# A chunked causal product: the product with V on 64-row chunks instead of 128-row tiles

## The chip, the cores and the metric

One core of a Trainium2 chip runs the whole program. The metric is the device time of one execution in microseconds (us); lower is better. The engines are TensorE (PE, with its weight loads shown apart as PEld), VectorE (DVE), ScalarE (ACT), GpSimd (POOL) and SyncE (SP, which issues the DMAs). Matrix products write to PSUM, which has eight banks of 128 partitions x 512 fp32 values.

## The reference

A transformer block on 16 sequences of 256 tokens with 256 channels. A modulated layer norm feeds an attention-like part with 16 heads of 128 channels; a second modulated norm feeds a mixture of 16 experts (6 taken per token) with a shared expert. The change touches the attention part alone. Cut to what matters:

```
q, k, v = (hs @ w.T + b).reshape(B, L, 16, 128)       # for each of the three
qn, kn  = l2norm(q), l2norm(k)
gv      = softplus(hs @ b_w.T + b_b)[..., None] * v
# chunks of c = 64 tokens, each by itself:
attn    = einsum('bnhid,bnhjd->bnhij', qn, kn)        # 64 x 64 per chunk and head
mask    = where(j <= i, exp(-0.1 * clip(j - i, 0)), 0)  # which is 1 where j <= i, else 0
out     = einsum('bnhij,bnhjd->bnhid', attn * mask, gv) * silu(hs @ og_w.T)
result  = out @ o_w.T + o_b
```

Chunks are independent: token i sees only the tokens j <= i of its own chunk of 64.

## The kernel before

The attention part works in 128 units. A unit is one tile of 128 tokens (two chunks) and one group of 4 heads; four units make a supertile pass (`i`, with `t` from 0 to 3), and the loop `for n in range(N + 2)` runs over units on every engine. The order of the work on each engine is written out by hand in this loop, and semaphores tie the engines together. Side tasks (norms, routing, turning of the next weights) are put into slots of the loop by `plan()`.

In step n TensorE does, in this order: the product for Q (`project`, six matrix instructions of 512 columns through `split_product`, L651; the split is into a high and a low part in fp32r), side tasks, the product for K, at t = 2 half of the output product, then `score(n - 1)`, the product for V, at t = 2 the other half of the output product, `attend(n - 1)`, `turn(n)` (eight transpositions, L847 and L852), side tasks, and at t = 1 the four products of the gate.

`score` (L866) makes, for each head and each chunk, a 64 x 64 block from the turned K and Q (fp32). The weights are 128 rows x 64 columns, and chunk c lands in partitions 64c to 64c+63 of bank `s_ps`, at the column of the block in a full 128 x 128 matrix: the blocks off the diagonal are not written. VectorE's `mask` (L1434) multiplies all 128 x 512 of `s_ps` by `causal`, a 128 x 128 matrix of ones and zeros which also zeroes the off-diagonal blocks, and writes `scores`. `attend` (L877) multiplies for each head the V tile (128 rows x 128 columns as weights) with the full 128 x 128 of `scores`, into bank `av_ps`:

```
for h in range(HG):
    at = slice(h * P, (h + 1) * P)
    mm = pe.matmul(av_ps[:, at], raw[V][(n - 1) % 2][:, at], scores[:, at], start=True, stop=True)
```

VectorE's `apply_gate` (L1449) multiplies `av_ps` by the gate into `gated` and signals `gated_done`; ScalarE's `hi_part` and VectorE's `lo_part` (L1457) split it for the output product. `score(n)` waits for `masked` of the unit before, because both use `s_ps`; `attend(n)` waits for `gated_done` of the unit before, because both use `av_ps`. An fp32 product shows as two matrix instructions in the records, each with a weight load of its own: L866 has 16 per unit for 8 calls, L877 has 8 per unit for 4 calls. A transposition shows as one.

The router's small products (L679) write 32-row strips of a bank from weights of 128 rows x 32 columns. After the 128 units the experts' part runs (`up`, `down`), in which the change has no line.

The constants are made once at the start by GpSimd (L574 to L584); TensorE and one step of VectorE wait for the semaphore `made`.

Of the kernel before, what the change touches and what calls it, by code (L numbers as in the profile page):

```python
# [6 lines left out]
ALU = mybir.AluOpType  # L7
# [3 lines left out]
P = 128  # L11
# [12 lines left out]
HG = 4  # L24
NG = NH // HG
CH = 64
# [12 lines left out]
Q, K, V, G, O = range(5)  # L39
# [7 lines left out]
def after(eng, sem, count):  # L47
    if count > 0:
        eng.wait_ge(sem, count)
# [6 lines left out]
def heads(ap):  # L56
    return ap.rearrange("p (h d) -> p h d", d=P)
# [77 lines left out]
def build(nc, x, q_w, q_b, k_w, k_b, v_w, v_b, b_w, b_b, og_w, o_w, o_b, gate_w, w13, w2, sw13, sw2, c, wmod, out):  # L135
    ctx = ExitStack()
    with ctx:
        sb = lambda name, shape, dt=FP32: ctx.enter_context(nc.sbuf_tensor(name, shape, dt))
# [15 lines left out]
        beta = sb("beta", [P, NT, NH])  # L154
        minus_half = sb("minus_half", [P, 2 * HG])
        primed = sb("primed", [P, 1])
        causal = sb("causal", [P, P])


        w_qkv = sb("w_qkv", [P, 2, 3, KC, 2, 512], F32R)  # L160
# [3 lines left out]
        raw = [[sb(f"{n}_sb{b}", [P, HG * P]) for b in range(2)] for n in "qkv"]  # L164
# [3 lines left out]
        inv_norm = [sb(f"inv_norm{b}", [P, 2 * HG]) for b in range(2)]  # L168
        v_scale = [sb(f"v_scale{b}", [P, HG]) for b in range(2)]
        q_t, k_t = sb("q_t", [P, HG * P]), sb("k_t", [P, HG * P])  # L170
        scores = sb("scores", [P, HG * P])
        gate = sb("gate", [P, HG, ST])
        gated = [sb(f"gated{b}", [P, HG, P]) for b in range(2)]
        gated_hi, gated_lo = sb("gated_hi", [P, HG, ST], F32R), sb("gated_lo", [P, HG, ST], F32R)
# [37 lines left out]
        boot_ps = [qt_ps, kt_ps, s_ps, av_ps, qt_ps, kt_ps, s_ps, av_ps, av_ps, qt_ps]  # L212
        boot_before = [0, 0, 0, 0, 1, 2, 3, 4, 8, 0]
        late_wmod = [[work[:, 0:512], work[:, 512:1024]], [acc[:, 1, 0:512], acc[:, 1, 512:1024]]]
        y_ps = [[qt_ps, kt_ps], [s_ps, av_ps]]
        g_ps, u_ps = proj_ps[0], [proj_ps[1], out_ps]

# [354 lines left out]
        @block.gpsimd  # L572
        def _(pool):
            pool.memset(ident, 0.0)  # L574
            pool.memset(minus_half[:, :], -0.5)
            pool.memset(causal[:, :], 1.0)
            pool.memset(prob_ext[:, :, E:E + 2], 2.0).then_inc(made, 1)
            pool.wait_ge(made, 1)
            pool.affine_select(out=ident, in_=ident, compare_op=ALU.not_equal, fill=1.0, base=0,
                               pattern=[[-1, P]], channel_multiplier=1)  # L580
            pool.affine_select(out=causal[:, :], in_=causal[:, :], compare_op=ALU.is_ge, fill=0.0, base=0,
                               pattern=[[1, P]], channel_multiplier=-1).then_inc(made, 1)
            pool.wait_ge(made, 2)
            pool.memset(causal[0:CH, CH:P], 0.0).then_inc(made, 1)  # L584
            pool.wait_ge(made, 3)

            def do(task):
                if task[0] == "stats":
                    v = norm_at[task[1:3]]
                    pool.wait_ge(eps_added, v + 1)  # L590
                    after(pool, xn_done, v)
                    pool.tensor_tensor(rstd[:, :], var_eps[:, :], minus_half[:, 0:TS], ALU.pow).then_inc(rstd_done, 1)
                elif task[0] == "tile" and task[1] == NM - 2 and task[2] == 0:
                    u = nat_at["tile", NM - 1]
                    pool.wait_ge(nat_turned, u - 1)
                    pool.memset(nat[u % 2][:, :], 0.0).then_inc(nat_padded, 1)

            for task in boot:
                do(task)
            for n in range(N):  # L600
                i, t = divmod(n, TS)
                b, s, g = t % 2, supertile(i), group(i)
                for task in side[n, 0]:
                    do(task)
                pool.wait_ge(guard_done, n + 1)
                after(pool, q_scaled, n - 1)
                after(pool, scale_done, n - 1)
                pool.tensor_tensor(inv_norm[b][:, :], guarded[b][:, :], minus_half[:, :], ALU.pow).then_inc(inverted, 1)  # L608
                pool.wait_ge(inverted, n + 1)
                q = heads(raw[Q][b][:, :])  # L610
                pool.tensor_tensor(q, q, inv_norm[b][:, 0:HG].unsqueeze(2).broadcast_to([P, HG, P]), ALU.mult)\  # L611
                    .then_inc(q_scaled, 1)
                after(pool, v_scaled, n - 1)
                pool.wait_ge(beta_ready, s + 1)
                pool.tensor_tensor(v_scale[b][:, :], inv_norm[b][:, HG:2 * HG],
                                   beta[:, s * TS + t, g * HG:(g + 1) * HG], ALU.mult).then_inc(scale_done, 1)
                pool.wait_ge(scale_done, n + 1)
                pool.wait_ge(biased[V], n + 1)
                v = heads(raw[V][b][:, :])
                pool.tensor_tensor(v, v, v_scale[b][:, :].unsqueeze(2).broadcast_to([P, HG, P]), ALU.mult)\  # L620
                    .then_inc(v_scaled, 1)
                for task in side[n, 1]:
                    do(task)
            for u in range(NU):
                for task in late[u]:
                    do(task)
# [1 line left out]

        @block.tensor
        def _(pe):  # L630
            pe.wait_ge(made, 3)


            ORDER = [(w, t) for t in range(2) for w in (Q, K, V)] + [("gate", h) for h in range(HG)] + \
# [220 lines left out]
            def score(n):  # L855
                pe.wait_ge(qt_copied, n)
                pe.wait_ge(kt_copied, n)
                after(pe, masked, n - 1)
                if n == 1:
                    pe.wait_ge(gained, 3)  # L860


                for h in range(HG):
                    for c in range(P // CH):
                        at = slice(h * P + c * CH, h * P + (c + 1) * CH)
                        mm = pe.matmul(s_ps[c * CH:(c + 1) * CH, at], k_t[:, at], q_t[:, at], start=True, stop=True)  # L866
                mm.then_inc(scored, 1)

            def attend(n):
                pe.wait_ge(masked, n)  # L870
                pe.wait_ge(v_scaled, n)
                after(pe, gated_done, n - 1)
                if n == 1:
                    pe.wait_ge(boot_lo, 10)
                for h in range(HG):
                    at = slice(h * P, (h + 1) * P)
                    mm = pe.matmul(av_ps[:, at], raw[V][(n - 1) % 2][:, at], scores[:, at], start=True, stop=True)  # L877
                mm.then_inc(attended, 1)


# [318 lines left out]
        def _(dve):  # L1199
# [196 lines left out]
            def late_modulation():  # L1396
                dve.wait_ge(mod_turned, 2)
                dve.tensor_copy(mod[:, 4:12, :], s_ps[:, 2 * P:4 * P].rearrange("p (r d b) -> p r d b", r=8, d=2)[:, :, 0, :])\
                   .then_inc(gained, 1)
                dve.wait_ge(made, 3)  # L1400
                dve.wait_ge(gained, 3)
                gain = mod[:, CB * KC:(CB + 1) * KC, :]
                dve.tensor_scalar(gain, gain, 1.0, None, ALU.add).then_inc(gained, 1)
                steps = 4
                for w in (GA, GB):
                    m, s = mod[:, w * KC:(w + 1) * KC, :], sign[:, :, :]
                    dve.wait_ge(gained, steps)
                    dve.tensor_scalar(s, m, 0.0, 2.0, ALU.is_ge, ALU.mult).then_inc(gained, 1)
                    dve.wait_ge(gained, steps + 1)
                    dve.scalar_tensor_tensor(out=m, in0=m, scalar=-1.0, in1=m, op0=ALU.mult, op1=ALU.max).then_inc(gained, 1)  # L1410
                    dve.wait_ge(gained, steps + 2)
                    dve.tensor_scalar(m, m, 0.25, None, ALU.max).then_inc(gained, 1)
                    dve.wait_ge(gained, steps + 3)
                    dve.scalar_tensor_tensor(out=m, in0=s, scalar=-1.0, in1=m, op0=ALU.add, op1=ALU.mult).then_inc(gained, 1)
                    steps += 4
                dve.wait_ge(gained, steps)
                for h in range(KC):
                    dve.tensor_scalar(ga_ob[:, h, :], mod[:, GA * KC + h, :], o_b_sb[:, h:h + 1], None, ALU.mult)\
                       .then_inc(gained, 1)
# [11 lines left out]
            def mask(n):  # L1431
                dve.wait_ge(scored, n)
                after(dve, attended, n - 1)
                dve.tensor_tensor(heads(scores[:, :]), heads(s_ps[:, :]),  # L1434
                                  causal[:, :].unsqueeze(1).broadcast_to([P, HG, P]), ALU.mult).then_inc(masked, 1)

            def sum_squares(n):
                dve.wait_ge(q_squared, n + 1)
# [4 lines left out]
            def apply_gate(n):  # L1443
                i, t = divmod(n - 1, TS)
                dve.wait_ge(attended, n)
                dve.wait_ge(gate_ready, HG * (i + 1))
                after(dve, gated_hi_done, n - 2)
                after(dve, gated_lo_done, n - 2)
                dve.tensor_tensor(gated[t % 2][:, :, :], heads(av_ps[:, :]), gate[:, :, t * P:(t + 1) * P], ALU.mult)\  # L1449
                   .then_inc(gated_done, 1)  # L1450

            def lo_part(n):
                i, t = divmod(n - 1, TS)
# [133 lines left out]
```

## Time and profile before

| | |
|---|---|
| Median of 3 runs | 2165.3 us (2164.62 to 2166.77) |
| The profiled execution, its own time | 2164.84 us |
| Its span, first to last instruction | 2163.1 us |
| PE busy | 2135.4 us (99%) |
| PEld busy | 1752.6 us (81%) |
| DVE busy | 1154.5 us (53%) |
| ACT busy | 1031.5 us (48%) |
| POOL busy | 522.2 us (24%) |

The span runs from the first instruction to the last; the execution's own time is 1.7 us longer. Busy time counts an instruction from its start to its end, and matrix instructions overlap, so a busy PE is not a PE at its peak. The attention units run from about 40 to 1328 us, the experts from there to the end.

### The profile page before, as it was taken

The page shows a single profiled execution, that of the slowest core. Times are in us where ns is not written, and L with a number is a line of the kernel's source. Part 1 is how long each engine was busy: PE and PEld are TensorE (multiplying, and loading weights), DVE is VectorE, ACT ScalarE, POOL GpSimd, SP SyncE. Part 2 cuts the span into 40 slices and gives each one's busy share as a digit, 9 for nine tenths or more (in the row PEclk, how much of TensorE's full clock was granted, in tenths as well). Part 3 has the DMA queues.
Part 4 walks back from the last instruction along what each step waited for, and adds up shares of the span by engine and source line. Part 5 has one row for each costly group of instructions (what it writes and reads, how often), then busy time and mean ns, then how long its engine had stood idle before and what let it go on. Part 6 is the DMA issues. An engine that isn't in the chain of part 4 may idle for free.

```text
span 2163.1 us, 36173 instructions
## 1 busy us (share of the span) xinstructions
PE 2135.4 (99%) x12463; PEld 1752.6 (81%) x12463; DVE 1154.5 (53%) x2174; ACT 1031.5 (48%) x3300; POOL 522.2 (24%) x540
## 2 busy tenths in 40 slices
PE   8999999999999999999999999999999999999999
PEld 6778888888888887878888888888888888888887
DVE  6555654555555555555554445555555455545554
ACT  6655664665665665565565453333332333333232
POOL 2433443443443343343343441000000000000000
PEclk9999999999999999999999999999999999999999
DMA  8574443254355354354233221342334234323221
GB/s 264 185 239 133 146 138 123 81 162 139 93 145 159 84 154 136 95 147 142 106 143 113 70 107 49 129 170 98 127 125 149 88 121 156 103 97 113 96 94 63
DMA packets 191892, 274.79 MB, mean 127 GB/s; under 512 B 99184, under 2 KB 132960, under 8 KB 191712
## 3 DMA queue, kind: packets, MB, share of 16 engines
q1 hardware_dynamic: 191712, 272.49, 39.6%
q8 instruction: 101, 1.65, 0.3%
q14 instruction: 79, 0.65, 0.1%
HBM read 214.79 MB, written 57.67 MB: 126 GB/s over the span
## 4 chain that ended last, share of the span: by engine, by line
PE 92%; DVE 3%; ACT 2%; issue 2%; DMA 1%; DVEq 0%; POOL 0%; SPq 0%; ACTq 0%; POOLq 0%
PE proj_ps L651 49%; PE out_ps L651 14%; PE av_ps L877 5%; PE s_ps L866 4%; PE s_ps L924 3%; PE av_ps L924 3%; PE qt_ps L924 3%; PE kt_ps L924 3%; PE qt_ps L847 2%; PE kt_ps L852 2%; DMA head_scr<-stage 1%; PE misc_ps L670 1%; PE out_ps L721 0%; ACT squares L1117 0%; PE misc_ps L679 0%
## 5 line engine op out<-in xcount | busy, mean ns | idle before, releaser
L651 PE MATMUL proj_ps<-w_qkv,h_t 128*128 128x512 f32 x2304 | 618.0, 406 | 10.3 <-DVE q_sb L1428 2.1
L651 PEld LDWEIGHTS proj_ps<-w_qkv,h_t 128*128 128x128 f32 x2304 | 407.9, 188 | 103.3 <-issue 20.2
L651 PE MATMUL proj_ps<-h_t,w_qkv 128*128 128x512 f32 x1800 | 444.2, 391 | 0.3 <-issue 0.2
L651 PEld LDWEIGHTS proj_ps<-h_t,w_qkv 128*128 128x128 f32 x1800 | 335.6, 188 | 70.2 <-issue 1.3
L608 POOL TENSOR_TENSOR inv_norm<-guarded,minus_half 128x8 f32<-128x8 f32 x128 | 209.4, 1636 | 741.9 <-DVE guarded L1441 741.9
L1108 ACT ACTIVATE q_t<-qt_ps 128x512 f32<-128x512 f32 x128 | 76.3, 596 | 303.9 <-PE qt_ps L847 303.4
L651 PE MATMUL proj_ps<-h_t,w_gate 128*128 128x512 f32 x768 | 190.2, 398 | 2.6 <-ACT gate L1131 1.3
L1428 DVE TENSOR_TENSOR v_sb<-proj_ps,bias 128x512 f32<-128x512 f32 x128 | 88.5, 691 | 190.0 <-PE av_ps L877 183.4
L1117 ACT ACTIVATE squares<-q_sb 128x128 f32<-128x128 f32 x512 | 151.4, 297 | 56.9 <-DVE q_sb L1428 52.4
L1428 DVE TENSOR_TENSOR q_sb<-proj_ps,bias 128x512 f32<-128x512 f32 x128 | 88.4, 690 | 165.5 <-PE proj_ps L651 160.7
L651 PEld LDWEIGHTS proj_ps<-h_t,w_gate 128*128 128x128 f32 x768 | 139.8, 188 | 40.2 <-ACT gate L1131 10.7
L1117 ACT ACTIVATE squares<-k_sb 128x128 f32<-128x128 f32 x512 | 151.1, 297 | 19.8 <-DVE k_sb L1428 18.2
L651 PE MATMUL out_ps<-gated_hi,w_out 128*128 128x512 f32 x512 | 158.0, 390 | 0.1
L651 PE MATMUL out_ps<-h_t,w_qkv 128*128 128x512 f32 x594 | 150.9, 389 | 0.0
L1428 DVE TENSOR_TENSOR k_sb<-proj_ps,bias 128x512 f32<-128x512 f32 x128 | 88.4, 690 | 116.1 <-PE proj_ps L651 115.7
L877 PEld LDWEIGHTS av_ps<-scores,v_sb 128*128 128x128 f32 x1024 | 133.9, 191 | 10.7
L1151 ACT ACTIVATE w_gate<-v_sb 128x512 fp32r<-128x512 f32 x100 | 63.2, 632 | 161.8 <-DVE v_sb L1499 161.8
L1151 ACT ACTIVATE w_gate<-squares 128x512 fp32r<-128x512 f32 x100 | 63.2, 632 | 158.8 <-DVE squares L1499 154.6
L620 POOL TENSOR_TENSOR v_sb<-v_sb,v_scale 128x512 f32<-128x512 f32 x128 | 135.6, 1059 | 10.0
L611 POOL TENSOR_TENSOR q_sb<-q_sb,inv_norm 128x512 f32<-128x512 f32 x128 | 135.2, 1056 | 10.0
L877 PE MATMUL av_ps<-scores,v_sb 128*128 128x128 f32 x1024 | 134.7, 274 | 0.0
L651 PEld LDWEIGHTS out_ps<-h_t,w_qkv 128*128 128x128 f32 x594 | 111.5, 188 | 23.5
(216 smaller groups left out, 3174.5 us busy)
## 6 DMA issues: line engine op xcount, KB each, us to landing
w_qkv<-tile_scr SPq DMA_DIRECT2D x100, 768.0 KB, 4.3
w_qkv<-head_scr SPq DMA_DIRECT2D x45, 1024.0 KB, 11.0
head_scr<-stage SPq DMA_DIRECT2D x30, 512.0 KB, 3.8
w_gate<-head_scr SPq DMA_DIRECT2D x15, 1024.0 KB, 4.9
w_out<-head_scr SPq DMA_DIRECT2D x15, 1024.0 KB, 4.9
tile_scr<-stage SPq DMA_DIRECT2D x25, 512.0 KB, 3.1
x_in<-_attn_hidden_states_dram SPq DMA_DIRECT2D x16, 512.0 KB, 6.7
h_scr<-stage SPq DMA_DIRECT2D x16, 512.0 KB, 3.3
```

The lines of the kernel that those rows point to most:

```text
L608: pool.tensor_tensor(inv_norm[b][:, :], guarded[b][:, :], minus_half[:, :], ALU.pow).then_inc(inverted, 1)
L611: pool.tensor_tensor(q, q, inv_norm[b][:, 0:HG].unsqueeze(2).broadcast_to([P, HG, P]), ALU.mult)\
L620: pool.tensor_tensor(v, v, v_scale[b][:, :].unsqueeze(2).broadcast_to([P, HG, P]), ALU.mult)\
L651: mm = pe.matmul(out, w, y, start=(j == 0 and m == 0), stop=(3 * j + m == n - 1))
L847: mm = pe.transpose(qt_ps[:, h * P:(h + 1) * P], raw[Q][b][:, h * P:(h + 1) * P], ident)
L866: mm = pe.matmul(s_ps[c * CH:(c + 1) * CH, at], k_t[:, at], q_t[:, at], start=True, stop=True)
L877: mm = pe.matmul(av_ps[:, at], raw[V][(n - 1) % 2][:, at], scores[:, at], start=True, stop=True)
L924: mm = pe.matmul(y_ps[a][h][:, :], tiles_w[:, w % 4, r, at], y, start=(m == 0 and j == 0), stop=(m == NM - 1 and j == 2))
L1108: act.activation(q_t[:, :], qt_ps[:, :], ACT.Copy).then_inc(qt_copied, 1)
L1117: m = act.activation(squares[:, what, at], raw[what][n % 2][:, at], ACT.Square, accum_out=sumsq[n % 2][:, what * HG + h:what * HG + h + 1])
L1151: act.activation(hid_hi[u % 2], hid[u % 2], ACT.Copy).then_inc(hid_hi_done, 1)
L1428: dve.tensor_tensor(raw[what][t % 2][:, :], proj_ps[at][:, :], bias[:, (i // 2) % 2, what, :], ALU.add)\
```

## The change

The scores are packed: chunk c of head h goes to partitions 64c to 64c+63 and columns 64h to 64h+63 of `s_ps`, so that scores, mask and `scores` are 128 x 256 instead of 128 x 512. `causal` becomes 128 x 64, the same triangle twice, made by two selections on 64 partitions each; its semaphore counts to 4 instead of 3. The product with V runs per head and chunk: weights of 64 rows x 128 columns, 64 columns moved. Chunk 0 writes to columns 0 to 255 of `av_ps`, chunk 1 to columns 256 to 511 of `s_ps`. `apply_gate` becomes two instructions, one for each chunk. `score` waits for `gated_done` of the unit before, since `s_ps` now also holds half of the product.

```
-        causal = sb("causal", [P, P])
+        causal = sb("causal", [P, CH])
-        scores = sb("scores", [P, HG * P])
+        scores = sb("scores", [P, HG * CH])
+        attended_ps = [av_ps[:, 0:HG * CH], s_ps[:, HG * CH:2 * HG * CH]]
 ...
-            pool.affine_select(out=causal[:, :], in_=causal[:, :], compare_op=ALU.is_ge, fill=0.0, base=0,
-                               pattern=[[1, P]], channel_multiplier=-1).then_inc(made, 1)
+                               pattern=[[-1, P]], channel_multiplier=1).then_inc(made, 1)
             pool.wait_ge(made, 2)
-            pool.memset(causal[0:CH, CH:P], 0.0).then_inc(made, 1)
+            pool.affine_select(out=causal[0:CH, :], in_=causal[0:CH, :], compare_op=ALU.is_ge, fill=0.0, base=0,
+                               pattern=[[1, CH]], channel_multiplier=-1).then_inc(made, 1)
             pool.wait_ge(made, 3)
+            pool.affine_select(out=causal[CH:P, :], in_=causal[CH:P, :], compare_op=ALU.is_ge, fill=0.0, base=0,
+                               pattern=[[1, CH]], channel_multiplier=-1).then_inc(made, 1)
+            pool.wait_ge(made, 4)
 ...
-            pe.wait_ge(made, 3)
+            pe.wait_ge(made, 4)
 ...
                 after(pe, masked, n - 1)
+                after(pe, gated_done, n - 1)
 ...
-                        mm = pe.matmul(s_ps[c * CH:(c + 1) * CH, at], k_t[:, at], q_t[:, at], start=True, stop=True)
+                        mm = pe.matmul(s_ps[c * CH:(c + 1) * CH, h * CH:(h + 1) * CH], k_t[:, at], q_t[:, at], start=True, stop=True)
 ...
                 for h in range(HG):
-                    at = slice(h * P, (h + 1) * P)
-                    mm = pe.matmul(av_ps[:, at], raw[V][(n - 1) % 2][:, at], scores[:, at], start=True, stop=True)
+                    at, to = slice(h * P, (h + 1) * P), slice(h * CH, (h + 1) * CH)
+                    for c in range(P // CH):
+                        rows = slice(c * CH, (c + 1) * CH)
+                        mm = pe.matmul(attended_ps[c][:, to], raw[V][(n - 1) % 2][rows, at], scores[rows, to],
+                                       start=True, stop=True)
 ...
-                dve.tensor_tensor(heads(scores[:, :]), heads(s_ps[:, :]),
-                                  causal[:, :].unsqueeze(1).broadcast_to([P, HG, P]), ALU.mult).then_inc(masked, 1)
+                dve.tensor_tensor(scores[:, :].rearrange("p (h n) -> p h n", n=CH),
+                                  s_ps[:, 0:HG * CH].rearrange("p (h n) -> p h n", n=CH),
+                                  causal[:, :].unsqueeze(1).broadcast_to([P, HG, CH]), ALU.mult).then_inc(masked, 1)
 ...
-                dve.tensor_tensor(gated[t % 2][:, :, :], heads(av_ps[:, :]), gate[:, :, t * P:(t + 1) * P], ALU.mult)\
-                   .then_inc(gated_done, 1)
+                for c in range(P // CH):
+                    m = dve.tensor_tensor(gated[t % 2][:, :, c * CH:(c + 1) * CH],
+                                          attended_ps[c].rearrange("p (h n) -> p h n", n=CH),
+                                          gate[:, :, t * P + c * CH:t * P + (c + 1) * CH], ALU.mult)
+                m.then_inc(gated_done, 1)
```

## Rows read from the trace of the kernel before

**Rows 1.** The page: busy time of each engine, then the chain that ended last.

```profile
PE 2135.4 (99%) x12463; PEld 1752.6 (81%) x12463; DVE 1154.5 (53%) x2174; ACT 1031.5 (48%) x3300; POOL 522.2 (24%) x540
...
PE 92%; DVE 3%; ACT 2%; issue 2%; DMA 1%; DVEq 0%; POOL 0%; SPq 0%; ACTq 0%; POOLq 0%
```

**Rows 2.** Waits, longest first: PE's, then PEld's (total us, times, longest us).

```profile
PE proj_ps L651 <- DVE q_sb L1428: 2.1, 3, 1.1
...
PEld s_ps L866 <- issue: 45.8, 128, 0.4
...
PEld misc_ps L679 <- issue: 4.0, 15, 0.4
```

**Rows 3.** Chain in order of time, 1000 to 1020 us (start us, us, what).

```profile
1003.57 0.61 PE s_ps L866 x16
...
1005.77 0.89 PE av_ps L877 x8
```

**Rows 4.** Timeline around the product with V (start us, us, instruction, count).

```profile
1005.38 0.39 PE L651 MATMUL proj_ps<-w_qkv,h_t 128*128 128x512 f32 x1
...
1005.61 1.05 PE L877 MATMUL av_ps<-scores,v_sb 128*128 128x128 f32 x8
...
1006.50 0.60 PE L847 MATMUL qt_ps<-ident,q_sb 128*128 128x128 f32 x4
```

**Rows 5.** Timeline around the scores, narrow stretches apart.

```profile
1003.17 0.40 PE L651 MATMUL proj_ps<-w_qkv,h_t 128*128 128x512 f32 x1
...
1003.50 0.14 PEld L866 LDWEIGHTS s_ps<-q_t,k_t 128*64 128x64 f32 x2 [0.37 <-issue]
...
1003.50 0.55 PEld L866 LDWEIGHTS s_ps<-q_t,k_t 128*64 128x64 f32 x16 [0.37 <-issue]
1003.50 0.69 PE L866 MATMUL s_ps<-q_t,k_t 128*64 128x64 f32 x16
...
1004.11 0.50 PE L651 MATMUL proj_ps<-w_qkv,h_t 128*128 128x512 f32 x1
...
1004.45 0.63 PE L651 MATMUL proj_ps<-w_qkv,h_t 128*128 128x512 f32 x2
```

**Rows 6.** One line's instructions: ns min/median/max; lines L877, L866, L847, L746.

```profile
L877 PEld LDWEIGHTS av_ps<-scores,v_sb x1024: 187/192/192, 43.0 to 1325.3; 128*128 128x128 f32 x171
L877 PE MATMUL av_ps<-scores,v_sb x1024: 270/275/275, 43.2 to 1325.4; 128*128 128x128 f32 x171
...
L866 PEld LDWEIGHTS s_ps<-q_t,k_t x2048: 132/138/139, 41.1 to 1322.8; 128*64 128x64 f32 x187
L866 PE MATMUL s_ps<-q_t,k_t x2048: 222/222/271, 41.1 to 1322.9; 128*64 128x64 f32 x187
...
L847 PEld LDWEIGHTS qt_ps<-ident,q_sb x512: 139/141/144, 27.1 to 1320.3; 128*128 128x128 f32 x171
...
L746 PEld LDWEIGHTS proj_ps<-ident,squares x4: 219/219/219, 6.2 to 6.5; 16*128 16x128 f32 x4
```

**Rows 7.** VectorE by line and shape, 40 to 1328 us (busy us, mean ns).

```profile
L1434 DVE TENSOR_TENSOR scores<-s_ps,causal 128x512 f32<-128x512 f32 x128 | 88.3, 690 | 1.9 <-PE s_ps L866 1.9
L1449 DVE TENSOR_TENSOR gated<-av_ps,gate 128x512 f32<-128x512 f32 x128 | 87.5, 683 | 0.7 <-PE av_ps L877 0.4
...
L1335 DVE TENSOR_TENSOR stage<-misc_ps,stage 128x256 fp32r<-128x256 f32 x9 | 3.7, 415 | 1.9 <-ACT stage L1071 1.9
```

**Rows 8.** Timeline of the unit with the least time between gating and scores.

```profile
1315.27 0.68 DVE L1449 TENSOR_TENSOR gated<-av_ps,gate 128x512 f32<-128x512 f32 x1
...
1317.08 0.39 PE L866 MATMUL s_ps<-q_t,k_t 128*64 128x64 f32 x6
```

**Rows 9.** Timeline of the start.

```profile
2.06 0.14 POOL L584 MEMSET causal<- 64x64 f32 x1
...
6.01 0.36 PE L746 MATMUL proj_ps<-ident,q_t 16*128 16x16 f32 x2 [6.01 <-ACT q_t L1076]
6.16 0.54 PEld L746 LDWEIGHTS proj_ps<-ident,squares 16*128 16x128 f32 x4
```

More of the change, by code:

```diff
@@ L579, in _ @@
             pool.affine_select(out=ident, in_=ident, compare_op=ALU.not_equal, fill=1.0, base=0,
-                               pattern=[[-1, P]], channel_multiplier=1)
-            pool.affine_select(out=causal[:, :], in_=causal[:, :], compare_op=ALU.is_ge, fill=0.0, base=0,
-                               pattern=[[1, P]], channel_multiplier=-1).then_inc(made, 1)
+                               pattern=[[-1, P]], channel_multiplier=1).then_inc(made, 1)
             pool.wait_ge(made, 2)
-            pool.memset(causal[0:CH, CH:P], 0.0).then_inc(made, 1)
+            pool.affine_select(out=causal[0:CH, :], in_=causal[0:CH, :], compare_op=ALU.is_ge, fill=0.0, base=0,
+                               pattern=[[1, CH]], channel_multiplier=-1).then_inc(made, 1)
             pool.wait_ge(made, 3)
+            pool.affine_select(out=causal[CH:P, :], in_=causal[CH:P, :], compare_op=ALU.is_ge, fill=0.0, base=0,
+                               pattern=[[1, CH]], channel_multiplier=-1).then_inc(made, 1)
+            pool.wait_ge(made, 4)
             def do(task):
@@ L1399, in late_modulation @@
                    .then_inc(gained, 1)
-                dve.wait_ge(made, 3)
+                dve.wait_ge(made, 4)
                 dve.wait_ge(gained, 3)
```

## The prediction

> **What bounds the kernel now.** Read the busy times and the chain first [rows 1]. PE is busy for 99% of the span and makes 92% of the chain that ended last; DVE, which the packing relieves, is busy for 53% and makes 3% of the chain. Then the waits [rows 2]: the reader is to see that PE's longest wait for another engine is 2.1 us in total over the whole run. So time that DVE saves comes back only if PE waits for it, and PE does not. What counts is how many nanoseconds of PE's stream each of the 128 units gains or loses. The chain in order of time [rows 3] gives the shares of a unit: 0.61 us for the scores, 0.89 us for the product with V, 128 x 0.89 = 114 us in all, 5% of the run. That is all that the change can attack, and it attacks it by halving the columns moved per instruction and doubling the instructions.
>
> **The product with V before.** In [rows 4] the last V-projection product starts at 1005.38, the first instruction of L877 at 1005.61, the eight last 1.05 us with 0.275 us each [rows 6], so they start (1.05 - 0.275) / 7 = 0.111 us apart and the last starts at 1006.39; the first transposition starts at 1006.50. From the last V projection to the first transposition: 1.12 us. There is no gap on either side: the weights are loaded under the product before.
>
> **What sets 0.111 us.** Two things cost columns. A matrix instruction of 128 moved columns takes 275 ns and one of 64 takes 222 ns [rows 6], 0.83 ns a column, so 128 columns occupy the array for 106 ns and 64 for 53 ns. A weight load of 128 columns takes 192 ns and one of 64 takes 138 ns [rows 6], 0.84 ns a column, so 128 columns of weights occupy the load path for 108 ns. Before, both terms are the same size, and nothing tells which one binds. After the change the moved columns are halved (53 ns), but the weights of V still have 128 columns; only their rows are halved. Whether rows matter is shown by L746: weights of 16 rows x 128 columns with 16 columns moved still start (0.54 - 0.219) / 3 = 0.107 us apart [rows 6, 9], though so few rows and moved columns leave nothing else to wait for. So I take 0.111 us for each load of one half of the rows.
>
> The Trainium skill says the same against this change: a weight load is timed by its columns, and a load of 32 rows x 128 columns takes as long as a full one ("TensorE: Matmul & The Clock Gate", section on LDWEIGHTS). By its figure, columns / 1.2 ns, a load would be 107 ns; 16 of them in a row would be 1.71 us a unit.
>
> **Do the two halves run side by side?** There are 16 instructions where there were 8. No row of before shows two row halves in turn. The nearest is the scores, which use two column halves in turn: two loads of 138 ns are done within 0.14 us [rows 5], so the second starts within 10 ns of the first, and the 16 loads take (0.55 - 0.138) / 7 = 0.059 us a pair. So halves of the array that do not overlap do run side by side there. I take the same for row halves, which have their own input partitions and, by this change, their own banks: 8 pairs, 0.111 us apart, thus the same 0.89 us as before. The bounds: one after the other, 16 x 0.111 = 1.78 us, 0.89 us more; or pairs as close as those of the scores, 8 x 0.059 = 0.47 us, 0.42 us less.
>
> **The change of shape of the array.** Here the change pays. Around the scores [rows 5] the last product of 128 x 128 weights starts at 1003.17 and the first weight load of the scores at 1003.50, 0.33 us later, with PEld idle for 0.37 us where it otherwise loads under the product before; [rows 2] say that it is so in all 128 units (45.8 us) and in 15 cases of L679, whose weights have 32 columns. On the way back, the last scores instruction starts at 1003.50 + 0.69 - 0.222 = 1003.97, the next weight load at 1004.11 (0.14 us later; loads are otherwise ahead), and the second product of the V projection at 1004.45 shows that the first really streamed from about 1004.45 - 0.23 = 1004.22. After the change the product with V stands between a V projection and transpositions that both use all 128 x 128, so each unit gets two more such switches. Counted from the last V projection: load at 0.33, first pair at 0.33 + 0.11 = 0.44, last pair at 0.44 + 7 x 0.111 = 1.22, the weights of the transposition at 1.22 + 0.14 = 1.36, and the transposition itself at about 1.43, as its load (141 ns against 192 ns, [rows 6]) has some 0.05 us less to do than the 0.11 us after the scores. Before it was 1.12. That is 0.31 us a unit, and 128 x 0.31 = 39.7 us. Bounds: 0.27 us if the first load overlaps more than that of the scores, 0.36 us if the transposition follows its load by the full 0.11 us, 34.6 to 46 us; and zero if halving the rows needs no such switch, which no row excludes.
>
> The Trainium skill has this as a rule too: changing the tiling mode drains TensorE, while tiles of one mode load and multiply in parallel ("TensorEngine Tiling (Array Packing)", section Key Properties). The trace agrees for column halves by the 0.37 us; row halves are not in it.
>
> **The scores.** The 16 instructions and their switches stay: another column in the bank changes neither. Zero, and I find nothing in the rows for a loss.
>
> **VectorE.** The mask falls from 128x512 (690 ns) to 128x256; the nearest row is L1335 with 415 ns, so -0.28 us. The gating becomes two of 128x256, 0.83 us instead of 683 ns, so +0.15 us [rows 7]. Net -0.13 us, 16 us over 128 units, all beside PE: hidden by PE's stream, worth zero. If DVE were late somewhere, the bounds are the 2.1 us that PE waited in all. Behind the longer gating stand on DVE a `lo_part` and the next bias sums; ScalarE's `hi_part` waits for it 0.15 us more, and the output product follows more than a Q and a K projection later.
>
> **The new wait.** `score` waits for the gating of the unit before. Behind it on PE stands everything, the V projection first. In the unit where these are nearest the gating ends at 1315.95 and the scores start at 1317.08 [rows 8]: 1.13 us of cover, provided by the transpositions and a projection, against 0.15 us more gating. Zero; were the cover gone, each further 0.1 us would be 12.8 us over all units.
>
> **The start.** GpSimd makes one selection more and waits once more. It ended at 2.20 us and PE began at 6.01 us, held by ScalarE [rows 9]; two selections instead of the fill of 0.14 us cannot use up 3.8 us. Zero.
>
> **Sum.** The profiled execution took 2164.84 us, its span 2163.1 us and 1.7 us around it, 0.5 us under the median of 2165.3 us. 2164.84 + 39.7 = 2204.5 us; by the median it would be 2205.0 us. The likeliest case's own range is 2197 to 2213 us.
>
> **The rivals.**
> *One half after the other.* The load path takes a single set of weights at a time, whatever its rows: 16 x 0.111 us. For it: 16-row loads cost as much as any [rows 9]. Against it: column halves do overlap in [rows 5]. Per unit 0.31 + 0.89 = 1.20 us, 153.6 us, 2318 us. Between it and the forecast lies partial overlap.
> *The shorter stream wins* (the other side). A load of 64 rows takes half as long (0.054 us), so that only the 64 moved columns bind and pairs follow each other 0.059 us apart as in the scores. Per unit 0.33 + 0.054 + 7 x 0.059 + 0.14 + 0.07 = 1.01 us against 1.12, so -0.11 us, -14 us, 2151 us. It decides as soon as pairs are closer than 0.07 us: at 0.111 - 0.31 / 7 the switches are paid. For it: the pairs of the scores. Against it: the two load durations and L746. The same page of the Trainium skill on tiling promises up to 2x where 64 rows or fewer are contracted (section Theoretical Speedup); half of 0.89 us would be 0.44 us, this case.
> *No switch for row halves.* Pairs at 0.111 us and no drain: 2165 us, no change. For it: nothing but that no row shows a row half; against it: the drain comes with both column shapes in the trace.
>
> **Chances.** Forecast 0.58; one after the other 0.15, with 0.06 for partial overlap between the two; shorter stream 0.12; no switch 0.09. A measurement of this kernel tells 0.2% (4.3 us) from no change. Slower: 0.58 + 0.15 + 0.06 = 0.79; same 0.09; faster 0.12. A range of 2151 to 2225 us holds the forecast, the two cheap rivals and some of the partial overlap, 0.81 in all; it leaves out the serial case.
>
> **What would show it.** In the profile after: PEld of L877 idle before it for about 0.37 us in 128 cases; 16 weight loads per unit, in pairs within 10 ns, pairs 0.11 us apart; the chain's share of L877 at about 0.9 us a unit, plus a later start of the transpositions; mask near 0.41 us and no wait of PE for `gated`. Pairs at 0.06 us, no idle time before L877, or single loads 0.11 us apart would each prove one of the rivals.

## The result and the profile after

The changed kernel takes 2195.55 us (2194.38 to 2196.46, 4 runs), the kernel before 2164.96 us beside it (2164.0 to 2166.77). The ratio is 1.014, with a 95% interval from 1.0122 to 1.0158: 30.6 us slower. The profiled execution has a span of 2194.0 us against 2163.1 us, 30.9 us more, at a granted clock of 0.999 against 1.000. The prediction had 2204.5 us, with 2197 to 2213 us for its likeliest case, so the time lies 1.5 us below that case's own range; only the wide range of 2151 to 2225 us, which also took in two rivals, holds it.

The page of the changed kernel: busy times, then the chain by engine, to lay beside [rows 1].

```profile
PE 2168.6 (99%) x13487; PEld 1747.1 (80%) x13487; DVE 1129.2 (51%) x2302; ACT 1030.1 (47%) x3300; POOL 524.4 (24%) x540
...
PE 95%; DVE 1%; ACT 1%; DMA 1%; issue 1%; SPq 0%; DVEq 0%; ACTq 0%
```

PE executes 1024 matrix instructions more and PE's part of the chain grows from 92% to 95%. DVE's busy time is 25.3 us less, and the kernel is slower all the same.

What PEld waited for in the changed kernel, longest first (total us, times, longest us), to lay beside [rows 2]:

```profile
PEld av_ps L885 <- issue: 46.3, 128, 0.4
PEld s_ps L871 <- issue: 45.8, 128, 0.4
PEld proj_ps L655 <- issue: 21.1, 61, 0.7
PEld proj_ps L655 <- ACT gate L1140: 6.6, 13, 1.6
```

And three rows of the same view of the kernel before that [rows 2] does not have:

```profile
PEld proj_ps L651 <- issue: 21.5, 62, 0.8
PEld proj_ps L651 <- ACT gate L1131: 10.7, 20, 0.8
...
PEld proj_ps L651 <- DVE v_sb L1428: 2.6, 6, 0.6
```

The second row of the changed kernel was there before. The first one is new: in all 128 units the weight load of the product with V, which used to start under the product before it, now starts late. All rows of this view that name another engine or a DMA, small ones too, add up to 20.8 us before and 12.8 us after.

One unit of the changed kernel in order of time (start us, us, instruction), to lay beside [rows 4]:

```profile
844.49 0.39 PE L655 MATMUL out_ps<-gated_lo,w_out 128*128 128x512 f32 x1
844.81 0.18 PEld L885 LDWEIGHTS av_ps<-scores,v_sb 64*128 64x128 f32 x1 [0.35 <-issue]
844.81 0.32 PE L885 MATMUL av_ps<-scores,v_sb 64*128 64x64 f32 x1
...
844.82 0.32 PE L885 MATMUL s_ps<-scores,v_sb 64*128 64x64 f32 x1
...
844.97 0.27 PE L885 MATMUL av_ps<-scores,v_sb 64*128 64x64 f32 x1
...
845.64 0.27 PE L885 MATMUL av_ps<-scores,v_sb 64*128 64x64 f32 x1
845.65 0.27 PE L885 MATMUL s_ps<-scores,v_sb 64*128 64x64 f32 x1
845.85 0.20 PEld L851 LDWEIGHTS qt_ps<-ident,q_sb 128*128 128x128 f32 x2
845.85 0.33 PE L851 MATMUL qt_ps<-ident,q_sb 128*128 128x128 f32 x1
```

The reader is to see three things. The two halves (`av_ps` and `s_ps`) start within 10 ns of each other. From the second pair to the eighth it is (845.64 - 844.97) / 6 = 0.112 us a pair, the spacing that the single instructions had before. And the stretch from the last 128-row product to the first transposition is 845.85 - 844.49 = 1.36 us, plus 0.05 us because that first transposition carries its own load (0.33 us instead of 0.27 us): 1.41 us, where it was 1.12 us [rows 4]. Measured to the first transposition of K (L852 before, L856 after), whose record has the same length in both kernels, the stretch is 1.56 us before and 1.86 us after, in 127 units to within 0.01 us. That is 0.30 us a unit, 38 us in 128 units. The run lost only 30.6 us, so some 7.5 to 8 us came back elsewhere.

VectorE in the changed kernel, by line and shape (busy us, mean ns), to lay beside [rows 7]:

```profile
L1443 DVE TENSOR_TENSOR scores<-s_ps,causal 128x256 f32<-128x256 f32 x128 | 54.3, 424 | 1.8 <-PE s_ps L871 1.8
...
L1460 DVE TENSOR_TENSOR gated<-av_ps,gate 128x256 f32<-128x256 f32 x128 | 53.4, 417 | 1.5 <-PE s_ps L885 0.9 <-issue 0.4
L1460 DVE TENSOR_TENSOR gated<-s_ps,gate 128x256 f32<-128x256 f32 x128 | 52.9, 413 | 0.0
```

The mask went from 690 to 424 ns, the gating from 683 to 417 + 413 ns: 0.12 us less a unit by the lengths of the records. But the second gating starts 0.08 us before the first ends, so the two together take 0.75 us, and the busy time, which counts an overlap once, falls by 0.20 us a unit, the 25.3 us.

### The profile page after: what moved, and what is told of

Its sections match the earlier page's. It is cut to its first block, busy times and chain, and to the rows that moved or that the text cites. A ratio compares the mean times of both kernels' runs of the same rounds, so it can differ in the third digit from the quotient of the medians.

```text
span 2194.0 us, 38476 instructions
## 1 busy us (share of the span) xinstructions
PE 2168.6 (99%) x13487; PEld 1747.1 (80%) x13487; DVE 1129.2 (51%) x2302; ACT 1030.1 (47%) x3300; POOL 524.4 (24%) x540
## 4 chain that ended last, share of the span: by engine, by line
PE 95%; DVE 1%; ACT 1%; DMA 1%; issue 1%; SPq 0%; DVEq 0%; ACTq 0%
PE proj_ps L655 51%; PE out_ps L655 14%; PE av_ps L885 6%; PE s_ps L871 4%; PE qt_ps L851 3%; PE s_ps L933 3%; PE av_ps L933 3%; PE qt_ps L933 3%; PE kt_ps L933 3%; PE kt_ps L856 2%; DMA head_scr<-stage 1%; PE misc_ps L674 1%; PE out_ps L725 0%; PE misc_ps L683 0%; ACT squares L1126 0%
## 5 line engine op out<-in xcount | busy, mean ns | idle before, releaser
L655 PEld LDWEIGHTS proj_ps<-w_qkv,h_t 128*128 128x128 f32 x2304 | 407.9, 188 | 102.2 <-issue 19.9
L1126 ACT ACTIVATE squares<-k_sb 128x128 f32<-128x128 f32 x512 | 151.2, 297 | 21.5 <-DVE k_sb L1437 19.9
L885 PEld LDWEIGHTS av_ps<-scores,v_sb 64*128 64x128 f32 x1024 | 123.4, 187 | 46.3 <-issue 46.3
L885 PE MATMUL av_ps<-scores,v_sb 64*128 64x64 f32 x1024 | 141.1, 278 | 0.0
L885 PE MATMUL s_ps<-scores,v_sb 64*128 64x64 f32 x1024 | 141.1, 278 | 0.0
```

Of the source, the lines that this page charges most:

```text
L655: mm = pe.matmul(out, w, y, start=(j == 0 and m == 0), stop=(3 * j + m == n - 1))
L885: mm = pe.matmul(attended_ps[c][:, to], raw[V][(n - 1) % 2][rows, at], scores[rows, to], start=True, stop=True)
L1126: m = act.activation(squares[:, what, at], raw[what][n % 2][:, at], ACT.Square, accum_out=sumsq[n % 2][:, what * HG + h:what * HG + h + 1])
```

## The experiments

Times below are medians; the kernel before stood beside each run (2165.5 to 2165.8 us). "The changed kernel" is the 2195.6 us above.

**Does the load bind, or the moving?** Two runs change only the columns moved by an instruction of the product with V, a third the columns of its weights.

```
-  at, to = slice(h * P, (h + 1) * P), slice(h * CH, (h + 1) * CH)
+  at, to = slice(h * P, (h + 1) * P), slice(h % 2 * P, (h % 2 + 1) * P)      # 128 moved
+  at, to = slice(h * P, (h + 1) * P), slice(h * CH, h * CH + CH // 2)        # 32 moved
+  at, to = slice(h * P, h * P + CH), slice(h * CH, (h + 1) * CH)             # 64 of weights, to partitions 0 to 63
```

> The changed kernel with 128 columns moved per instruction of the product with V instead of 64 (the columns of two heads, so the product is not that of the reference; weights, order and banks as they were). Theory 'the longer of the two' (the load of 128 columns, 0.108 us, and the moving overlap, as the prediction had it): 128 columns move in 0.107 us, no longer than the load, pairs stay 0.11 us apart, 2195 to 2200 us. Theory 'one after the other' (within a row half the next load starts only when the columns before have moved; the trace after shows the load 0.056 us ahead of its product): load 0.054 plus 0.107, pairs 0.165 us apart, 8 x 0.054 = 0.43 us more a unit, 55 us, about 2250 us.

> The changed kernel with 32 columns moved per instruction of the product with V instead of 64; half of each chunk's columns is left out. Theory 'the longer of the two': the load of 0.108 us still binds, pairs 0.11 us apart, 2195 us. Theory 'one after the other': 0.054 + 0.027, pairs 0.085 us apart, 8 x 0.027 = 0.21 us less a unit, 27 us less, about 2168 us.

Measured: 2201.8 us with 128 columns (ratio to before 1.0164, 1.0149 to 1.0179) and 2192.8 us with 32 (1.0124, 1.0109 to 1.0139). Two instructions of one half, timeline of the run with 128 columns:

```profile
1015.85 0.27 PE L885 MATMUL av_ps<-scores,v_sb 64*128 64x128 f32 x1
...
1015.96 0.27 PE L885 MATMUL av_ps<-scores,v_sb 64*128 64x128 f32 x1
```

and of the run with 32 columns:

```profile
1009.92 0.27 PE L885 MATMUL av_ps<-scores,v_sb 64*128 64x32 f32 x1
...
1010.03 0.27 PE L885 MATMUL av_ps<-scores,v_sb 64*128 64x32 f32 x1
```

Both are 0.11 us apart. Had load and moving been in series, the runs would have been 55 us slower and 27 us faster than the changed kernel; they are 6 us slower and 3 us faster. That is the last pair of a unit, behind which no load of the product with V follows: from the last of its loads to the first load of the transpositions it is 0.31 us with 128 columns, 0.26 us with 64 and 0.23 us with 32. 64 columns more to move are 0.053 us x 128 = 7 us, 32 fewer are 0.027 us x 128 = 3 us. So I had misread the trace after: that a load is recorded 0.056 us ahead of its product says nothing on what overlaps, and the record's start moves with the columns while its 272 ns stay.

> The changed kernel with weights of 64 rows x 64 columns in the product with V (half of each head's channels is left out), 64 columns moved as before. The two runs with 128 and 32 moved columns left the pairs 0.111 us apart, so the load of 128 columns is taken to bind. If so, 64 columns of weights load in 0.054 us, the 64 moved columns need 0.053 us, and pairs come 0.058 us apart as those of the scores do: 7 x 0.053 = 0.37 us less a unit, 47 us less than the changed kernel, about 2148 us. If something else sets 0.111 us (a fixed cost of each pair of row halves), 2195 us.

Measured: 2149.5 us (0.9923, 0.9908 to 0.9938), 46 us under the changed kernel. Timeline of that run, with the weight loads left out:

```profile
1003.33 0.22 PE L885 MATMUL av_ps<-scores,v_sb 64*64 64x64 f32 x1
1003.33 0.22 PE L885 MATMUL s_ps<-scores,v_sb 64*64 64x64 f32 x1
1003.38 0.22 PE L885 MATMUL av_ps<-scores,v_sb 64*64 64x64 f32 x1
...
1003.62 0.22 PE L885 MATMUL s_ps<-scores,v_sb 64*64 64x64 f32 x1
1003.77 0.66 PE L851 MATMUL qt_ps<-ident,q_sb 128*128 128x128 f32 x4
```

It is 0.058 us a pair. The columns of the weights set the pace of the changed kernel, and the weights of V have 128 of them whatever the rows. This is also the rule of the Trainium skill that the prediction weighed (page "TensorE: Matmul & The Clock Gate", section on LDWEIGHTS); 0.112 us a pair is close to the 107 ns estimated from its figure. That the total came so close to the expected 47 us is partly luck: eight pairs became shorter and not seven, 0.43 us a unit or 54 us, and some 8 us of it were lost again to waits, of which more below.

**Are the halves really side by side, and how far apart may they stand?** Chunk 0 alone:

```
-  for c in range(P // CH):
+  for c in range(1):
```

> The changed kernel with the product with V for chunk 0 alone; that of chunk 1 is left out, so 8 instructions a unit instead of 16. If the halves run side by side, the second one is free: 7 ns a unit, 1 us, 2194 to 2195 us. If part of the time is the number of instructions, up to 8 x 0.05 us a unit, 50 us less.

Measured: 2195.3 us (1.0137, 1.0122 to 1.0153), against 2195.6 us. The second half of the product with V is free: leaving it out gains nothing. Then the order of the same 16 instructions; first all of chunk 0, then all of chunk 1:

```
-  for h in range(HG):
-      for c in range(P // CH):
+  for c in range(P // CH):
+      for h in range(HG):
```

> The changed kernel with the two loops of the product with V exchanged: all four heads of chunk 0 first, then all four of chunk 1. Same instructions, same result. Theory A (row halves run side by side only where they stand next to each other in the order of the program): 16 starts 0.11 us apart instead of 8 pairs, about 0.78 to 0.89 us more a unit, 100 to 114 us more than the changed kernel, about 2300 us. Theory B (TensorE looks far enough ahead in its queue to pair them anyway): the same as the changed kernel, 2195 us.

Measured: 2256.8 us (1.0419, 1.0401 to 1.0436), 61 us more than the changed kernel and so neither theory. The timeline shows why:

```profile
1012.84 0.77 PE L885 MATMUL av_ps<-scores,v_sb 64*128 64x64 f32 x5
1013.34 0.18 PEld L885 LDWEIGHTS s_ps<-scores,v_sb 64*128 64x128 f32 x1
1013.34 0.32 PE L885 MATMUL s_ps<-scores,v_sb 64*128 64x64 f32 x1
...
1013.72 0.72 PE L885 MATMUL s_ps<-scores,v_sb 64*128 64x64 f32 x5
```

Five instructions of chunk 0 are started when the first of chunk 1, the ninth in the order of the program, starts; the last four of chunk 1 start after all of chunk 0 and run alone, 0.11 us apart. The second half is 0.50 us late instead of 0.01 us, and 0.49 x 128 = 63 us. So TensorE did start the other half ahead of its turn, past three instructions (the sixth to the eighth) that had not started. This suggests a rule: an instruction of the other half may start with three earlier ones still to come, no more. It was tested with one more order:

```
+  for two in range(HG // 2):
+      for c in range(P // CH):
+          for h in (2 * two, 2 * two + 1):
```

> The changed kernel with the product with V in the order: two heads of chunk 0, the same two heads of chunk 1, then the other two heads. Same instructions, same result. With all four heads of chunk 0 ahead, the first instruction of chunk 1 (the ninth) started 7 ns behind the fifth, with three earlier ones not yet started, and a unit took 0.49 us more. If that is the rule (an instruction of the other half may start with three earlier ones still to come, no more), here chunk 1's first, the fifth, starts right behind the first and nothing is lost: 2195 us. If only direct neighbours pair without loss, the halves start up to two instructions apart, 0.1 to 0.2 us a unit, 13 to 28 us more, 2208 to 2223 us.

Measured: 2201.2 us (1.0172, 1.0155 to 1.0189), 5.7 us more: closer to the first theory, but not free. Timeline, with the weight loads left out:

```profile
678.49 0.32 PE L886 MATMUL av_ps<-scores,v_sb 64*128 64x64 f32 x1
678.50 0.32 PE L886 MATMUL s_ps<-scores,v_sb 64*128 64x64 f32 x1
...
678.98 0.27 PE L886 MATMUL av_ps<-scores,v_sb 64*128 64x64 f32 x1
679.00 0.31 PE L886 MATMUL s_ps<-scores,v_sb 64*128 64x64 f32 x1
679.09 0.27 PE L886 MATMUL av_ps<-scores,v_sb 64*128 64x64 f32 x1
679.15 0.27 PE L886 MATMUL s_ps<-scores,v_sb 64*128 64x64 f32 x1
```

The first pair is 0.01 us apart, as the rule has it. At the fifth pair the other half's instruction is the thirteenth in the program and may start only when the ninth has; its load, which otherwise runs ahead, comes late, and from there on the halves are 0.05 us apart, 0.05 x 128 = 6 us. The rule agrees with both orders; the exact depth in other mixes was not tried.

**What does a change of the array's shape cost?** The scores have such a change in both kernels. First without one, on the kernel before:

```
-  for c in range(P // CH):
-      at = slice(h * P + c * CH, h * P + (c + 1) * CH)
-      mm = pe.matmul(s_ps[c * CH:(c + 1) * CH, at], k_t[:, at], q_t[:, at], start=True, stop=True)
+  at = slice(h * P, (h + 1) * P)
+  mm = pe.matmul(s_ps[:, at], k_t[:, at], q_t[:, at], start=True, stop=True)
```

> The kernel before with the scores as four full 128 x 128 products a unit instead of eight of 64 x 64; the mask zeroes the rest, so the result is the reference's. No change of the array's shape is left around the scores. Theory 'switch': the eight instructions cost 8 x 0.111 = 0.89 us and PEld no longer sits idle before them; before, the block costs 8 x 0.059 = 0.47 us plus 0.35 us for the two switches, 0.82 us. So 0.07 us more a unit, 9 us, about 2175 us, with 45.8 us of idle time before L866 gone. Theory 'no price of a switch' (the idle time is only how the trace draws a load that could not be early): 0.89 instead of 0.47 us, 54 us more, about 2219 us.

Measured: 2176.2 us (1.0046, 1.0029 to 1.0063), 10.7 us more for an expected 9 us. Its chain in order of time:

```profile
1004.76 0.89 PE s_ps L865 x8
```

and PEld's waits have no row for the scores any more. The four full products, eight instructions, take 0.89 us. The eight blocks of 64 x 64, sixteen instructions in pairs, take 8 x 0.059 = 0.47 us, 0.42 us less, and yet the kernel before is only 10.7 / 128 = 0.08 us a unit faster. The difference of 0.34 us a unit is what the change of shape costs, into the scores and out of them together. Then half as many switches:

```
+  if n % 2 == 0:
+      return
+  for _ in range(2):
       for h in range(HG):
...
-  mm.then_inc(scored, 1)
+  mm.then_inc(scored, 2)
```

> The kernel before with the scores' 16 instructions run twice in every second unit and not at all in the others (the other units' scores are left out): as many instructions, half as many changes of the array's shape. Theory 'switch': 64 x 0.35 = 22 us less, about 2143 us. If a switch costs nothing, the same as before, 2165 us.

Measured: 2170.4 us (1.0022, 1.0013 to 1.0031), 4.9 us slower, where 22 us less were expected. PEld's waits in that run:

```profile
PEld s_ps L869 <- issue: 22.9, 64, 0.4
PEld av_ps L880 <- DVE scores L1437: 22.0, 50, 0.4
```

The idle time of the switches is halved, 22.9 us for 45.8 us, and as much is now spent waiting for the mask: in the units without scores nothing on PE covers the K bias sum and the mask behind it on DVE. The next run puts the mask ahead of that sum in those units.

> The run with the scores of two units' instructions in every second unit, and in the units without scores VectorE runs the mask ahead of the K bias sum instead of behind it (the other units' scores are left out, as there). The first run came out at 2170 us although PEld's idle time before the scores halved (22.9 us for 45.8): PE waited 22.0 us for the mask in 50 units, where no scores block covers the K bias sum and the mask behind it. If the switch costs 0.35 us and only this new wait ate the gain, the wait goes and about 22 us of the gain shows: 2145 to 2153 us. If switches cost nothing on their own, the time stays at 2165 us or above.

Measured: 2156.1 us (0.9958, 0.9941 to 0.9974), 9.5 us faster than before. PEld's waits:

```profile
PEld proj_ps L651 <- issue: 31.6, 74, 1.2
PEld s_ps L869 <- issue: 22.8, 64, 0.4
PEld proj_ps L651 <- ACT gate L1134: 16.8, 26, 1.3
```

The wait for the mask is gone, 14.3 us with it. The time is still above the expected 2145 to 2153 us: of the 22 us, 12.5 us did not show. The wait for the gate's ScalarE step grew from 10.7 us in the kernel before to 16.8 us, and the idle time ahead of projections for which the view names no one from 21.5 to 31.6 us; what stands behind this larger part was not found. The switch itself costs what was said: from the last product ahead of the scores to the third behind them it is 1.51 us with 16 instructions and 1.97 us with 32, so the second sixteen cost the 0.46 us of their pairs and nothing more. But a microsecond taken out of PE's stream is not a microsecond of the run in this kernel.

**Where do the 7.5 us come back?** The same give and take, the other way round. The mask alone, on the kernel before, and then the gating in two as well:

```
-  dve.tensor_tensor(heads(scores[:, :]), heads(s_ps[:, :]),
-                    causal[:, :].unsqueeze(1).broadcast_to([P, HG, P]), ALU.mult).then_inc(masked, 1)
+  to = P if n == 1 else CH
+  dve.tensor_tensor(heads(scores[:, :])[:, :, 0:to], heads(s_ps[:, :])[:, :, 0:to],
+                    causal[:, 0:to].unsqueeze(1).broadcast_to([P, HG, to]), ALU.mult).then_inc(masked, 1)
```

> The kernel before with the mask on 64 of each head's 128 columns (from the second unit on; the other columns of the scores stay as the first unit left them), 128x256 instead of 128x512 on VectorE. This is the part of the change that relieves VectorE, alone. The prediction's view: no engine that PE waits for gets earlier, 2165 us, within 2 us. The other view: the 7.5 us that came back between the products with V are VectorE's, and show here too, about 2158 us.

> The kernel before with VectorE's work as in the changed kernel: the mask on 64 of 128 columns (the others stay as the first unit left them) and the gating in two instructions; TensorE as before. The mask alone gave 3.7 us back. View A: VectorE's load is what gives back, and two gatings take half of it away: 2163 to 2164 us; then most of the 7.5 us of the changed kernel comes from PE's own 0.30 us a unit, which the other engines use to catch up. View B: it is all VectorE: about 2158 us.

Measured: 2161.8 us (0.9983, 0.9974 to 0.9993) with the mask alone, 3.7 us faster; 2163.7 us (0.9991, 0.9982 to 1.0) with both, 1.9 us faster and at the edge of what can be told. The two intervals overlap, so which of the two gives more is not told. VectorE's relief as the changed kernel has it is worth about 2 of the 7.5 us. The gate stage shows where the rest is found. A unit at t = 1 in the kernel before:

```profile
809.41 0.60 PE L847 MATMUL qt_ps<-ident,q_sb 128*128 128x128 f32 x4
...
811.95 0.68 DVE L1449 TENSOR_TENSOR gated<-av_ps,gate 128x512 f32<-128x512 f32 x1
812.02 1.24 PEld L651 LDWEIGHTS proj_ps<-h_t,w_gate 128*128 128x128 f32 x6 [0.62 <-DVE v_sb L1428]
...
813.21 1.12 ACT L1131 ACTIVATE gate<-proj_ps 128x512 f32<-128x512 f32 x2
...
813.84 0.76 PEld L651 LDWEIGHTS proj_ps<-h_t,w_gate 128*128 128x128 f32 x4 [0.58 <-ACT gate L1131]
```

and the same unit after the change:

```profile
826.87 0.66 PE L851 MATMUL qt_ps<-ident,q_sb 128*128 128x128 f32 x4
...
827.69 2.59 PEld L655 LDWEIGHTS proj_ps<-h_t,w_gate 128*128 128x128 f32 x12
...
829.23 0.41 DVE L1460 TENSOR_TENSOR gated<-s_ps,gate 128x256 f32<-128x256 f32 x1
...
830.21 1.13 ACT L1140 ACTIVATE gate<-proj_ps 128x512 f32<-128x512 f32 x2
...
830.84 1.23 PEld L655 LDWEIGHTS proj_ps<-h_t,w_gate 128*128 128x128 f32 x6 [0.56 <-ACT gate L1140]
```

From the first transposition to the end of the gating it is 3.22 us before and 2.77 us after; the gate's ScalarE step, which may not overwrite the gate before that, starts 3.80 us and 3.34 us behind the transposition. PE's third gate product, which needs the bank that this step empties, starts 4.43 us behind the transposition before and 3.97 us after. In this unit the wait that went is the one for VectorE's bias sum (L1428), 0.62 us ahead of the second gate product: after the change twelve loads run through without it. Over the run PEld's wait for L1131 falls from 10.7 us to 6.6 us, and the 2.6 us for L1428 go.

What makes the waits shorter? Four runs have the same work on VectorE, that of the changed kernel, and differ in the length of PE's unit, here from the last full product ahead of the product with V to the first transposition of K. Next to each stands what came back, that is 128 times the change of this stretch less the measured change, and the sum of PEld's waits for other engines and DMAs:

| Run | stretch, us | in 128 units, us | measured, us | came back, us | PEld's waits, us |
|---|---|---|---|---|---|
| kernel before | 1.557 | | | | 20.8 |
| weights of 64 columns | 1.432 | -16.0 | -16.0 | 0 | 20.5 |
| kernel before with VectorE's work as after | 1.557 | 0 | -1.9 | 2 | 19.9 |
| changed kernel | 1.858 | +38.5 | +30.6 | 8 | 12.8 |
| all of chunk 0 first | 2.353 | +101.9 | +90.9 | 11 | 9.8 |

The longer the unit, the more comes back, and PEld's waits fall by about as much. So the larger part, 5 to 6 of the 7.5 us, comes with PE's own longer unit, in which the other engines catch up. That it is VectorE that catches up is read from the gate unit above and was not isolated.

**A faster version.** The rows of before show a second kind of drain: PEld idle for 21.5 us in 62 cases ahead of a projection, 40 of them, with 16 us, behind a PE instruction that does nothing but wait for PE's own last transposition and signal `nat_turned`. On the kernel before:

```
+  turned_by = lambda j: chunk_at[(*nat_order[j], 1)] + 1
...
-  sp.wait_ge(nat_turned, u - 1)
+  sp.wait_ge(side_filled, turned_by(u - 2))
...
-  if h == KC - 1:
-      pe.wait_ge(side_filled, chunk_at[task] + 1)
-      pe.nop().then_inc(nat_turned, 1)
...
```

> The kernel before without the 40 instructions that do nothing but wait for TensorE's own last transposition and then signal nat_turned (L713, L725); the DMA queue and GpSimd wait for side_filled at the same count instead. Same result. In the trace of before the next product starts to stream 0.39 us later behind such a wait (0.73 us from the last transposition to the second product for 0.34 us), as a drain of the array costs. 40 x 0.39 = 15.6 us less, about 2150 us, if nothing else is late then; nothing if other engines take over, 2165 us.

Measured: 2153.1 us (0.9943, 0.9928 to 0.9957), 12.5 us faster than the kernel before and 42 us faster than the changed one, with the whole computation in place. PEld's waits:

```profile
PEld proj_ps L652 <- ACT gate L1126: 11.2, 19, 1.6
PEld proj_ps L652 <- issue: 7.1, 24, 1.4
```

The 21.5 us have become 7.1 us, 14.4 us less; of the expected 15.6 us some 3 us did not show, and PEld's waits for DVE's bias sums (L1428 before) grew by as much, from 4.7 to 7.8 us.

## Why the prediction was right, and where it was not

- *PE's stream decides.* Right in direction: DVE fell by 25.3 us and the run grew by 30.6 us.
- *The load of 128 columns binds at 0.111 us.* Right: 0.112 us measured, unmoved by 32 or 128 moved columns, halved by 64 columns of weights.
- *The halves run side by side.* Right: 7 to 10 ns apart; one half alone takes the same time. It holds because the program alternates them.
- *Two more switches, 0.31 us a unit.* Right: 0.30 us measured. Its parts hold as well, once a record is read by its length. An instruction that moves 64 columns takes 222 ns where it waits for nothing [rows 6]; the first pair's record takes 320 ns and starts 0.32 us behind the last projection, so by this reading it streams from about 0.32 + 0.10 = 0.42 us, where the forecast had 0.44. The last pair's record takes 272 ns and starts at 1.16 us, so it streams from about 1.21 us, where the forecast had 1.22. The next load comes at 1.36 us as forecast, 0.15 us behind that, as at the scores (0.14). The starts of the records alone would mislead here: 0.32 us ahead of the first pair, 0.20 us behind the last.
- *The scores unchanged, the new wait covered, the start covered.* Right: PEld's idle time before the scores is 45.8 us in both, and PE has no wait for the gating. PE's first instruction comes at 6.4 us and not at 6.0, but kernels whose start is that of the kernel before show 5.9 to 6.5 us.
- *Everything else on DVE, ACT and in the waits worth zero, with 2.1 us as the bound.* This step failed. 39.7 us were forecast and 30.6 us came: the units' product with V costs 38 us more, and 7.5 us went back through the gate stage and other small waits. The bound was misread. The 2.1 us are the longest row of PE's waits for an engine after the start, not their sum (at the start there is one of 6.0 us for ScalarE); and the loads' own rows, 10.7 us for the gate on ScalarE among them, add up to 20.8 us, which the prediction did not count. It asked what VectorE's relief is worth, but not what a unit that is 0.3 us longer gives back.
- *VectorE's net 0.13 us a unit.* Mis-sized: 0.20 us, as the two gatings overlap by 0.08 us and the mask took 424 ns, where 415 were taken. This moved no more than the 2 us that VectorE's relief is worth.
- The rivals: the serial one fell with the 7 to 10 ns between the halves, the shorter stream with the 0.112 us, and the one without a switch with the 46.3 us of idle time.

## What to carry to other kernels

Splitting the rows of a product gains nothing when the columns of the weights set its pace, and it costs about 0.3 us whenever instructions of full size stand on both sides of it: count the changes of shape in the stream, not the multiplications. Where halves are used, alternate them call by call; four calls apart they cost 0.49 us a unit here, two calls apart 0.05 us. And where one engine is busy for 99%, add up its small waits, those of the weight loads too, before a gain or a loss in its stream is taken one for one: of 38 us added 7.5 us came back, and of 22 us removed only 9.5 us could be kept.

## What the hardware showed that I had not expected

TensorE starts an instruction for the other half of the array ahead of its turn, past up to three that have not started (the ninth right behind the fifth), and it does so with its weight load. A matrix instruction's record keeps its length (272 ns for 32, 64 and 128 moved columns) when the load sets the pace; only the first of a block shows the columns (293, 320 and 373 ns). So a record can begin before its columns move: the first of a block is 98 ns longer than an instruction of 64 or of 128 columns that waits for nothing (222 and 275 ns), a later one of 64 columns 50 ns. That also explains two gaps that look different: from the start of the last record to the next full-size load it is 0.20 us after loads of 128 columns and 0.15 us after loads of 64, and in both the load comes 0.07 us before the record's end (1003.62 + 0.22 - 1003.77, and 845.65 + 0.27 - 845.85).
